# Recommendation tower on one core: vectors innermost in the copies, compares on fp32 ids, and a new order of the slots

## The edit

- ScalarE's copies out of `turned` and `picked` into `vecs` walk the same elements with the vector index innermost instead of the sample index. The layout of `vecs` stays.
- VectorE turns each table's ids from int32 to fp32 in place, once for both halves of the table, waits for that, and compares the fp32 ids.
- Rounds 1, 3 and 5 gather one more table and pick one less (`EXTRA`); the picks of a tile are dealt to the gaps by a formula.
- On TensorE, layer 1 of tile t-1 goes behind the grams of tile t, and layer 2 of tile t-2 into tile t. ScalarE and VectorE follow: `keep_pairs` at a slot's end, `relu_h1` behind `pack`, `layer3` of tile t-2 behind `fold`.
- The ids of the fourth couple, the dense rows of tile 1 and the seventh table are asked for ahead of the weights.

```diff
--- before.py
+++ after.py
@@ -40,7 +40,7 @@
 TILES_IN_ALL = 16
 ROUNDS_IN_ALL = TILES_IN_ALL // 2
 
-EXTRA = [4, 0, 0, 0, 0, 0, 0, 0]
+EXTRA = [4, 1, 0, 1, 0, 1, 0, 0]
 
 
 STREAM = [(r, i, c) for r in range(ROUNDS_IN_ALL) for i in range(NP - EXTRA[r]) for c in range(PARTS_OF[i])]
@@ -54,13 +54,35 @@
 IDS_BUFFERS = 2
 
 
+
 GAP_Z, GAP_A, GAP_B, GAP_C, GAP_D, GAP_E = range(6)
 GAPS = 6
-FIRST_SHARES = [16, 16, 16, 8, 0, 16]
-SHARES = [0, 6, 8, 8, 4, 18]
+AHEAD = 8
+BEHIND_FIRST_GRAM, BEHIND_GRAM = 16, 5
+ROUND_END = [sum(1 for (q, _, _) in STREAM if q <= r) for r in range(ROUNDS_IN_ALL)]
+
+
+def picks_before_gram(t):
+
+    r = t // 2
+    if r + 1 == ROUNDS_IN_ALL:
+        return len(STREAM)
+    return ROUND_END[r] + AHEAD + (t % 2) * (ROUND_END[r + 1] - ROUND_END[r]) // 2
+
+
+def shares_of(t):
+
+    behind = BEHIND_FIRST_GRAM if t == 0 else BEHIND_GRAM
+    if t == 0:
+        return [16, 16, 16, AHEAD, 0, behind]
+    n = picks_before_gram(t) - picks_before_gram(t - 1) - (BEHIND_FIRST_GRAM if t == 1 else BEHIND_GRAM)
+    n = max(n, 0)
+    return [0, n // 4, n // 4, n - n // 4 * 2 - n // 7, n // 7, behind]
+
+
 PICK_AT = [0]
 for _t in range(TILES_IN_ALL):
-    for _share in (FIRST_SHARES if _t == 0 else SHARES):
+    for _share in shares_of(_t):
         PICK_AT.append(min(PICK_AT[-1] + _share, len(STREAM)))
 
 GROUP = 4
@@ -103,11 +125,6 @@
         return len(UNITS)
     r, i, c = STREAM[at]
     return UNIT_AT[r, i, half_of(i, c)]
-
-
-def built_before_l3(t):
-
-    return min(units_used(t, GAP_B) + UNIT_BUFFERS, len(UNITS))
 
 
 def built_before_gram(t):
@@ -216,7 +233,7 @@
         pairs_ps = small[0:CHUNK, 0:CHUNKS * P].rearrange("p (c s) -> p c s", c=CHUNKS)
         pre2 = small[:, 0:H2]
         final_pairs = [gram[1][0:CHUNK, 0:P], gram[0][0:CHUNK, 0:(CHUNKS - 1) * P]]
-        final_pre1 = [pre1[:, 0, :], picked[0][:, 0, 0, :], picked[1][:, 0, 0, :], turned[1][:, 0, :]]
+        final_pre1 = [turned[0][:, 0, :], picked[0][:, 0, 0, :], picked[1][:, 0, 0, :], turned[1][:, 0, :]]
 
         idx_landed = sem("idx_landed")
         rowid_landed = sem("rowid_landed")
@@ -228,6 +245,7 @@
         ids_landed = [sem(f"ids_landed{b}") for b in range(IDS_BUFFERS)]
         dense_landed = sem("dense_landed")
         rows_landed = [sem(f"rows_landed{k}") for k in range(LANDINGS)]
+        ids_cast = sem("ids_cast")
         first_kept = sem("first_kept")
         last_kept = sem("last_kept")
         w1d_summed = sem("w1d_summed")
@@ -256,7 +274,7 @@
 
         def by_batch(v):
 
-            return v.rearrange("p (q j) v -> p v j q", j=4)
+            return v.rearrange("p (q j) v -> p j q v", j=4)
 
         def shifted_of(first, last):
 
@@ -332,16 +350,17 @@
             load_table(4)
             load_ids(2)
             load_table(5)
+            load_dense(1)
+            load_ids(3)
+            load_table(6)
             sp.dma_start(w1d2, w1_dense.rearrange("(a p) n -> p a n", a=2)).then_inc(w1d_landed, 16)
             sp.dma_start(w1p[:, :, :], w1_pairs.rearrange("(c p) n -> p c n", c=CHUNKS)).then_inc(w1p_landed, 16)
-            load_table(6)
             sp.dma_start(w2s[:, :, :], w2.rearrange("(c p) n -> p c n", p=P)).then_inc(weights_landed, 16)
             with nc.allow_non_contiguous_dma(reason="a few hundred words, once"):
                 sp.dma_start(b1s[:, :], b1.rearrange("(c p) -> p c", p=P)).then_inc(weights_landed, 16)
             sp.dma_start(b2s[:, :], on_all(b2)).then_inc(weights_landed, 16)
             sp.dma_start(w3s[:, :], on_all(w3.rearrange("n o -> (n o)"))).then_inc(weights_landed, 16)
-            load_dense(1)
-            asked = 3
+            asked = 4
             for t in range(TILES):
                 if 1 < t + 1 < TILES:
                     load_dense(t + 1)
@@ -386,7 +405,7 @@
                 if g == 0:
                     nc.scalar.copy(dense_t[t % 2][:, :], turned[n % 2][:, 0, :])
                 nc.scalar.copy(by_batch(vecs[t % 3][:, :, group[0]:group[-1] + 1]),
-                               turned[n % 2][:, 0:len(group), :].rearrange("p v (j q) -> p v j q", j=4)
+                               turned[n % 2][:, 0:len(group), :].rearrange("p v (j q) -> p j q v", j=4)
                                ).then_inc(turned_kept, 1)
 
             def keep_picked(n):
@@ -397,7 +416,7 @@
                 act.wait_ge(onehot_used, units_through(n))
                 low = VECS - 1 - members[-1]
                 for s in range(2):
-                    src = picked[n % 2][:, 0:len(members), s, :].rearrange("p v (j q) -> p v j q", j=4)
+                    src = picked[n % 2][:, 0:len(members), s, :].rearrange("p v (j q) -> p j q v", j=4)
                     last = nc.scalar.copy(by_batch(vecs[(2 * r + s) % 3][:, :, low:low + len(members)]), src)
                 last.then_inc(picked_kept, 1)
 
@@ -438,16 +457,16 @@
             def first_slot():
                 split_first(0)
                 split_first(1)
+                split_first(2)
                 act.wait_ge(zeroed, 1)
                 keep_ended(0, GAP_Z)
                 keep_turned(0, 0)
-                split_first(2)
+                split_first(3)
                 keep_turned(0, 1)
-                split_first(3)
+                split_first(4)
                 keep_ended(0, GAP_A)
-                split_first(4)
+                split_first(5)
                 keep_turned(0, 2)
-                split_first(5)
                 keep_turned(0, 3)
                 keep_ended(0, GAP_B, GAP_C)
                 for g in range(4, len(groups_of(0))):
@@ -456,17 +475,14 @@
                 keep_gram(act, nc.scalar.copy, 0, ACT_QUADRANTS, gram_kept_act)
                 keep_held(0, GAP_B, GAP_C, GAP_D)
                 pack(0)
+                keep_held(0, GAP_E)
                 split_first(6)
-                keep_held(0, GAP_E)
+                keep_pairs(0)
 
             def slot(t):
-                keep_pairs(t - 1)
                 keep_turned(t, 0)
                 keep_turned(t, 1)
                 keep_ended(t, GAP_A)
-                if t == 1:
-                    act.wait_ge(weights_landed, 16 * WEIGHT_DMAS)
-                relu_h1(t - 1)
                 keep_turned(t, 2)
                 keep_turned(t, 3)
                 keep_ended(t, GAP_B, GAP_C)
@@ -476,20 +492,24 @@
                     keep_turned(t, g)
                 keep_ended(t, GAP_D)
                 keep_gram(act, nc.scalar.copy, t, ACT_QUADRANTS, gram_kept_act)
-                if t % 2 == 0:
-                    keep_held(t, GAP_A, GAP_B, GAP_C, GAP_D)
+                keep_held(t, GAP_A, GAP_B, GAP_C, GAP_D)
                 if t == 1:
                     split_first(8)
-                    split_first(9)
                 pack(t)
+                if t == 1:
+                    act.wait_ge(weights_landed, 16 * WEIGHT_DMAS)
+                relu_h1(t - 1)
                 keep_ended(t, GAP_E)
                 keep_held(t, GAP_E)
+                if t == 1:
+                    split_first(9)
+                keep_pairs(t)
 
             def last_slot():
                 t = LAST
-                keep_pairs(t - 1)
                 keep_turned(t, 0)
                 keep_turned(t, 1)
+                keep_ended(t, GAP_A, GAP_B)
                 relu_h1(t - 1)
                 for g in range(2, len(groups_of(t))):
                     keep_turned(t, g)
@@ -537,10 +557,14 @@
                 dve.wait_ge(ids_landed[n % IDS_BUFFERS], 16 * (n // IDS_BUFFERS + 1))
                 if u >= UNIT_BUFFERS:
                     dve.wait_ge(onehot_used, u - UNIT_BUFFERS + 1)
+                ids = idb[n % IDS_BUFFERS][0:ROWS_PER_PART, i % 2, :]
+                if h == 0:
+                    nc.vector.tensor_copy(ids.bitcast(F32), ids).then_inc(ids_cast, 1)
+                    dve.wait_ge(ids_cast, u // 2 + 1)
                 half = PARTS_OF[i] // 2
                 for c in range(half):
                     at = h * half + c
-                    last = nc.vector.tensor_scalar(onehot[u % UNIT_BUFFERS][:, c, :], idb[n % IDS_BUFFERS][0:ROWS_PER_PART, i % 2, :],
+                    last = nc.vector.tensor_scalar(onehot[u % UNIT_BUFFERS][:, c, :], ids.bitcast(F32),
                                                    rowid[i][:, at:at + 1], None, ALU.is_equal)
                 last.then_inc(onehot_ready, 1)
 
@@ -588,27 +612,27 @@
             fold(0)
 
             for t in range(1, TILES):
-                built = built_before_gram(t - 1)
                 if t == 1:
                     dve.wait_ge(w1d_landed, 16)
                     nc.vector.tensor_tensor(w1d[:, :], w1d2[:, 0, :], w1d2[:, 1, :], ALU.add).then_inc(w1d_summed, 1)
                     split_last(6)
-                for u in range(built, built_before_l3(t)):
+                if t == 2:
+                    split_last(8)
+                    split_last(9)
+                for u in range(built_before_gram(t - 1), built_before_gram(t)):
                     build(u)
```

(44 more changed lines are left out.)

## The computation

```python
e = stack([tbl_f[ids[:, f]] for f in range(26)], axis=1)      # 2048 x 26 x 128, fp32
sd = einsum('bfd,bd->bf', e, dense)                           # dense: 2048 x 128
ss = einsum('bfd,bgd->bfg', e, e)
z = concatenate([dense, sd, ss[:, iu, ju]], axis=1)           # upper triangle: 325 pairs
h = concatenate([z, dense], axis=1)                           # 607 wide
h = maximum(h @ W_top1 + b_top1, 0)                           # 512
h = maximum(h @ W_top2 + b_top2, 0)                           # 256
y = h @ W_top3                                                # 2048 x 1
```

## Baseline

| | |
|---|---|
| time, median of 3 | 481.25 us (480.76 to 486.76) |
| the profiled execution, its own time | 480.84 us |
| its span in the trace | 478.0 us |
| mean granted TensorE clock | 0.939 of full speed |
| TensorE matmul busy | 380.3 us (80%), 4344 matmuls |
| VectorE busy | 301.3 us (63%) |
| GpSimd busy | 274.6 us (57%) |
| ScalarE busy | 213.0 us (45%) |
| chain that ended last | TensorE 56%, VectorE 22%, issue 8%, DMA 6%, ScalarE 4% |

### One profiled run, no edit

One profiled execution on the slowest core, in us unless ns is written; L12 is line 12 of the kernel. 1 busy time (PEld: TensorE's weight loads), 2 busy tenths in 40 slices (PEclk: granted clock), 3 DMA queues, 4 the chain that ended last, 5 costly groups with the idle time before them and its releaser, 6 DMA issues.

```text
span 478.0 us, 10822 instructions
## 1 busy us (share of the span) xinstructions
PE 380.3 (80%) x4344; PEld 363.4 (76%) x4344; DVE 301.3 (63%) x856; ACT 213.0 (45%) x443; POOL 274.6 (57%) x268
## 2 busy tenths in 40 slices
PE   0675878778797988889797897879797897879595
PEld 0675777677796988789797897879697897879584
DVE  4775766826838676685838767585838768581423
ACT  1440435345344533544453543544453453544463
POOL 5777467337174674737575574737666476747300
PEclk9967978869899998999899998999989999989899
DMA  7997242523122432313232343414332342211100
GB/s 164 228 237 180 56 121 53 148 43 84 38 77 64 57 94 55 79 31 83 69 71 69 45 99 55 77 30 88 71 67 74 35 91 66 77 36 51 30 1 1
DMA packets 25349, 36.97 MB, mean 77 GB/s; under 512 B 6419, under 2 KB 19219, under 8 KB 25300
## 3 DMA queue, kind: packets, MB, share of 16 engines
q1 hardware_dynamic: 16852, 18.97, 20.8%
q0 software_dynamic: 8448, 17.32, 13.1%
HBM read 36.26 MB, written 0.01 MB: 76 GB/s over the span
## 4 chain that ended last, share of the span: by engine, by line
PE 56%; DVE 22%; issue 8%; DMA 6%; ACT 4%; SPq 3%; DVEq 0%; ACTq 0%
PE picked L638 23%; DVE onehot L543 14%; PE gram L691 8%; PE pre L650 8%; PE turned L672 6%; PE small L658 5%; DMA idb<-in_picked_ids 3%; DVE dots L559 3%; PE pre L647 3%; DVE blocks L281 2%; PE small L704 2%; DMA vecs<-in_table 2%; DVE late L566 1%; DVE parts L530 1%; ACT parts L379 1%
## 5 line engine op out<-in xcount | busy, mean ns | idle before, releaser
L369 POOL DMA_INDIRECT rows<-in_table,idx x264 | 274.4, 1039 | 172.6 <-PE turned L672 99.1
L638 PE MATMUL picked<-onehot,parts 125*128 125x256 f32 x1328 | 200.4, 306 | 67.2 <-DVE onehot L543 46.3
L638 PEld LDWEIGHTS picked<-onehot,parts 125*128 125x128 f32 x1328 | 181.2, 206 | 75.7 <-issue 45.9
L543 DVE TENSOR_SCALAR onehot<-idb,rowid_small 125x256 fp32r<-125x256 int32 x384 | 113.6, 368 | 38.5 <-DMA idb<-in_picked_ids 33.9
L388 ACT COPY vecs<-turned 128x512 f32<-128x512 f32 (+1 forms) x82 | 73.2, 991 | 34.3 <-PE turned L672 34.3
L543 DVE TENSOR_SCALAR onehot<-idb,rowid_large 125x256 fp32r<-125x256 int32 x280 | 80.0, 364 | 0.0
L691 PE MATMUL gram<-vecs 128*59 128x54 f32 x2048 | 62.7, 219 | 16.2 <-DVE blocks L281 12.7
L691 PEld LDWEIGHTS gram<-vecs 128*59 128x59 f32 x2048 | 58.9, 134 | 20.5 <-ACT blocks L281 14.7
L281 ACT COPY blocks<-gram 27x216 f32<-27x216 f32 x160 | 52.7, 330 | 38.9 <-PE gram L691 35.1
L401 ACT COPY vecs<-picked 128x256 f32<-128x256 f32 x76 | 41.4, 655 | 52.2 <-PE picked L638 51.5
L566 DVE TENSOR_TENSOR late<-small,b2s 128x256 f32<-128x256 f32 x16 | 6.8, 424 | 91.4 <-PE small L658 91.4
(11 more groups left out here) (55 smaller groups left out, 127.6 us busy)
## 6 DMA issues: line engine op xcount, KB each, us to landing
idb<-in_picked_ids SPq DMA_DIRECT2D x38, 256.0 KB, 5.2
rows<-in_table,idx POOLq DMA_INDIRECT x264, 3.8
vecs<-in_table SPq DMA_DIRECT2D x6, 448.0 KB
staged<-in_table SPq DMA_DIRECT2D x4, 560.0 KB
dense_rows<-in_dense SPq DMA_DIRECT2D x16, 64.0 KB
w1p<-in_w_pairs SPq DMA_DIRECT2D x1, 702.0 KB
late<-in_w_dense SPq DMA_DIRECT2D x1, 512.0 KB, 6.9
w2s<-in_w SPq DMA_DIRECT2D x1, 512.0 KB, 12.7
```

What stands on the lines that cost most here:

```text
L369: pool.indirect_dma_start(rows[:, n % ROW_BUFFERS, :], None, tables[f], bass.IndirectOffsetOnAxis(ap=idx[:, t, f:f + 1], axis=0),).then_in ...
L543: last = nc.vector.tensor_scalar(onehot[u % UNIT_BUFFERS][:, c, :], idb[n % IDS_BUFFERS][0:ROWS_PER_PART, i % 2, :], rowid[i][:, at:at + 1 ...
L638: last = nc.tensor.matmul(dst, parts[i][:, c, a, :], onehot[u % UNIT_BUFFERS][:, c % half, :], start=(c == 0 and a == 0), stop=(c == PARTS ...
```

## On the chip

Faster: a run takes 12.3% less time than it did.

| | before | after |
|---|---|---|
| time, median of 10 runs each | 482.55 us | 423.07 us |
| ratio | | 0.8767 (95% interval 0.8729 to 0.8806) |
| the profiled execution, its own time | 480.84 us | 424.22 us |
| its span | 478.0 us | 422.4 us |
| mean granted TensorE clock | 0.939 | 0.96 |

A forecast was written before the change was run, and what follows sets the result against it. TensorE sets the pace and VectorE holds it up. From 481 us, 28 for one-hots, 4 for packed dots, 6 for picks and 8 at the start come off: 435 us, 8 times in 10 within 420 to 458 us.

The forecast's parts named there:

- At half, 634 compares shed 82 us of VectorE's work: VectorE's one-hot building: fp32 compares take between 0.265 us and half of it; at half, 634 shed 82 us.
- 28 of the 33.7 us for one-hots and 4 of the 4.7 us for the packed dots go: TensorE's waits on VectorE, 100 to 460 us: picks lose 28 of 33.7 us, turning of pairs 4 of 4.7 us.
- If the compare is no faster, the casts lie on the chain with 36 us and only 18 us of the rest come in, about 499 us: Strongest way to a slower kernel: fp32 compare stays at 0.265 us, 80 casts cost 36 us; slower by over 2%: 0.03.
- At the start 8 us go: Kernel start: the chain waits 9.08 us for ids issued after the weights; asking for them first saves 8 us.
- Three rounds pick one table less, 6 us: TensorE's picks: 60 matmuls fewer at 0.122 us save 7 us, less 1 us for six more turns.
- The grams' wait for blocks stays: TensorE's grams: their 12.7 us wait for blocks, 100 to 460 us, remains.
- GpSimd, with a gather every 1.25 us, leaves little room: GpSimd's gathers: one every 1.25 us, seventeen in a tile of some 23 us, may eat part of the gain.
- The chain hardly waits for ScalarE's copies: ScalarE's copies: they change, but the chain hardly waits for them; no saving entered in the sum.

## Looking back

### Why the prediction was right in its number and wrong in its main step

**What made the kernel faster.** The main cause is that the layers were moved, with layer 1 of the tile before now behind the grams. Moving the layers alone, with the old dealing of picks, int32 ids and old copies, gave 423.71 us against 480.37 us on the same chip; the whole change gave 423.07 us against 482.55. The mechanism is cover: when TensorE is through with the grams, VectorE goes on copying blocks and folding (transposing the dot products) for some 4 us (284.3 to 288.2 us in a middle tile) and builds no one-hots; TensorE used to go straight to 18 picks, emptied the store of one-hots and stood still 2.0 to 2.7 us, tile after tile. Layer 1's 32 matmuls need nothing that VectorE makes in this stretch and fill 3.6 us of it. With the layers moved the picks' wait for one-hots from 100 us on fell from 33.7 to 0.3 us. Moving VectorE's layer 3 alone, without layer 1, gave nothing (483.16 against 480.34 us), for the stop behind the grams stayed; putting that layer 3 back among the one-hots, with layer 1 behind the grams, kept the gain (426.77 us). A kernel with layer 1 alone moved was not run, so the share of layer 2's and the relu's later place is not told apart from it; that it is layer 1's cover that counts is read from the timelines and from these two runs.

**"At half, 634 compares shed 82 us of VectorE's work": wrong.** The prediction held that comparing fp32 ids instead of int32 ones may take half the time. This is the step that failed. An fp32 compare takes 0.291 us where an int32 one takes 0.294 us (0.263 us from start to start with either, where no gap lies between), and with the casts left out the changed kernel took 415.25 us, a ratio to before of 0.8657 against 0.8767 with them. The casts cost 5 to 8 us and bring nothing. VectorE's busy time rose from 301.3 to 318.0 us where it was to fall. The price of the casts themselves was about right: there are 73 and not 80, and the 73 take 21.5 us of VectorE's time where 24 us were allowed. The Trainium skill (VectorE: DVE Perf Modes, The perf-mode tier table) lists `tensor_scalar` on fp32 in SBUF at a double rate. The trace shows no gain of fp32 over int32. It does not show that both run at a single rate: every compare here has 256 elements a partition, so the time per element cannot be told from the fixed time of an instruction. From start to end a compare took 0.37 us in the mean, a cast of as many elements 0.295 us and an fp32 addition of as many 0.424 us. The int32 compare's source and destination lie in SBUF too, which is the condition that the prediction named; so the 0.265 us that it started from may have been the faster rate already, and halving it had no row behind it.

**"28 of the 33.7 us for one-hots and 4 of the 4.7 us for the packed dots go": right in size, 33.3 and 3.7 us went, but in the main for another reason.** The prediction named layer 1 behind the grams as work for TensorE while VectorE folds, in one sentence and without a price of its own. That was the cause: with the layers alone moved, and compares no faster, the same two waits fell to 0.3 and 1.0 us.

**"If the compare is no faster, the casts lie on the chain with 36 us and only 18 us of the rest come in, about 499 us": wrong.** This was the prediction's strongest way to a slower kernel. Its condition was met, the compare was no faster, but its two prices were not: the casts cost 5 to 8 us, and moving the layers alone was worth 56.7 us.

**"At the start 8 us go": wrong.** Tile 1 began at 59.8 us before and at 60.4 us after. The prediction had the start wait for ids issued after the weights and end that wait by asking for them first. Only one more couple's ids (those of two picked tables) were asked for first, and these came in time. The next couple's were asked for at 36.84 us, right behind the last weight, and the chain waits 10.94 us for them where it was 9.08. No run was made on the start alone.

**"Three rounds pick one table less, 6 us": not measured by itself.** The 60 matmuls are gone (1328 to 1268). The prediction's 0.122 us for one is the row of the weight loads (2.44 us for 20); the 20 matmuls beside it took 2.65 us, so the slip is under 1 us. With the new dealing and the picks less, but without the layers moved, the kernel was slower, 507.97 us. Behind the moved layers these, the new copies and the earlier requests together were worth 8.5 us (423.71 against 415.25 us, both without casts and on the same chip).

**"The grams' wait for blocks stays": right**, 12.7 and 11.8 us. **"GpSimd, with a gather every 1.25 us, leaves little room": it had enough.** A gather still comes every 1.25 us, and TensorE's turns waited 1.7 us for rows in the whole kernel.

**"The chain hardly waits for ScalarE's copies": a little off.** With the old walk of these copies put back the changed kernel took 425.94 us instead of 423.07, a ratio of 0.8877 against 0.8767: 3 to 5 us, close to the noise.

**What the sum lacked: TensorE's rate.** With only the layers moved, TensorE issued as many matmuls from tile 1 to tile 15 as before (3815 and 3822) and was busy 311.1 us instead of 328.1, at a mean granted clock of 0.98 against 0.95. So 17 us of the gain are not idling taken away but shorter busy time, and most of it is the clock: from tile 1 to tile 15 of the kernel before, TensorE was busy for 36.9 us at half the clock, with the layers moved for 12.2 us; the same work at the full clock takes half of that, so some 12 of the 17 us are the clock, by estimate. Where the other 5 come from is not shown. The idling itself fell from 64.7 to 21.6 us.

The prediction's sum had 32 us of idling between the tiles, 8 us at the start, 6 us for the picks and nothing for the clock or the tail. In the whole change 38.4 us of idling and 21.4 us of busy time went between tiles 1 and 15, the start lost 0.6 us and the tail 3.6 us. That the number came out within 12 us (435 against 423.07) is therefore in part luck: idling that was to go by faster compares went by the reorder, and the clock, which the sum did not have, stood in for the 8 us of the start.

### What to carry to other kernels

When two engines pass buffers to each other in fixed order, look at the stretch in which the producer has other work, and put into the consumer's list there something that needs nothing from it: here moving the layers, which put 3.6 us of layer 1 behind the grams of each tile, was worth 57 us. Without such cover the stop only moved or stayed: dealing the picks anew made the kernel 27.6 us slower, and moving VectorE's layer 3 alone made it no faster. And measure a conversion that is meant to speed up what follows by a small run of its own, before a whole change rests on it.

### What the runs showed of the hardware

- A stop of TensorE costs more than its length. In the kernel with only the picks dealt anew, seven turns of 128x128 right behind a stop of 3.37 us took 1.70 us, at a granted clock of 0.50 (300.9 to 303.3 us); in the changed kernel, where no such stop comes ahead, seven took 0.93 us, at 1.00 (257.4 to 258.2 us). That is the two levels, 1.2 and 2.4 GHz. The mean granted clock was 0.90 in the two kernels with a stop of 3.0 to 3.5 us behind nearly every tile's grams, 0.94 in the kernel before with stops of 2.0 to 2.7 us, and 0.96 to 0.97 in the five without them.
- ScalarE's copy of 512 words a partition from PSUM to SBUF took 1.129 us when each word written lay 512 bytes behind the last, and 0.614 us when four neighbouring words were written before the step (means of 66 copies each). The Trainium skill (SBUF — State Buffer, Door 1: The DMA port swizzle) has lines of 16 bytes in SBUF, with a penalty for each new line; four fp32 words are one such line, and the trace agrees in direction. The walk of the source changed with that of the result, so the runs do not tell which of the two sets the time.
- A cast in place of 125x256 words from int32 to fp32 took VectorE 0.295 us from start to end, in the mean of 73; a compare of as many words took 0.37 us from start to end, with int32 and with fp32 ids, and the next one started 0.263 us after it.
